# Another order of pieces, banks and engine queues up to the first scores of a Flamingo block

**Trace summary.** How to read it: one execution, slowest core, us unless ns; L and a number is a source line. 1 busy time by engine, 2 the same in 40 slices (tenths; PEclk the granted TensorE clock), 3 DMA queues, 4 the chain that set the end, 5 groups by cost and what they waited for, 6 DMA issues and landing times. The chain is left out here.

```text
span 295.8 us, 4232 instructions; the slowest of 8 cores (289.1 to 295.8 us)
## 1 busy us (share of the span) xinstructions
PE 270.1 (91%) x1397; PEld 196.0 (66%) x1397; DVE 199.7 (67%) x433; ACT 189.0 (64%) x409; POOL 146.7 (50%) x146
## 2 busy tenths in 40 slices
PE   8789987999999999999988999988889988999993
PEld 3467865778878878776766888776677655643461
DVE  0679986578385575855646369799486677964574
ACT  1477936677577485756542655779797677942563
POOL 0037699998778769769421538582610003202201
PEclk9999999999999999999999999999999999996999
DMA  5999661612140322403079639996842230000001
GB/s 92 286 286 270 225 203 39 188 60 100 44 142 11 134 60 83 144 19 123 0 192 301 219 113 292 268 312 179 258 143 71 60 120 1 2 0 3 0 0 71
DMA packets 8581, 37.82 MB, mean 128 GB/s; under 512 B 1136, under 2 KB 2544, under 8 KB 4976
## 3 DMA queue, kind: packets, MB, share of 16 engines
q1 hardware_dynamic: 8560, 37.56, 41.3%
HBM read 37.03 MB, written 0.52 MB: 127 GB/s over the span
## 5 line engine op out<-in xcount | busy, mean ns | idle before, releaser
L415 POOL TENSOR_TENSOR w_lo<-raw,w_hi 128x512 fp32r<-128x512 f32 x50 | 67.1, 1352 | 21.8 <-ACT w_hi L1231 21.8
L139 PE MATMUL bank<-w_hi,nt_hi 128*128 128x512 f32 x112 | 45.5, 406 | 1.5 <-DVE h L1778 0.9
L140 PE MATMUL bank<-w_hi,nt_lo 128*128 128x512 f32 x112 | 44.2, 395 | 0.0
L141 PE MATMUL bank<-w_lo,nt_hi 128*128 128x512 f32 x112 | 44.2, 395 | 0.0
L1231 ACT ACTIVATE w_hi<-raw 128x2048 fp32r<-128x2048 f32 x14 | 26.9, 1918 | 6.0 <-PE bank L141 5.9
L1292 ACT ACTIVATE prob<-bank,nmax 128x384 f32<-128x384 f32 (+1 forms) x32 | 20.1, 633 | 9.8 <-DVE nmax L1669 9.8
L139 PEld LDWEIGHTS bank<-w_hi,nt_hi 128*128 128x128 f32 x112 | 21.1, 188 | 7.0 <-DVE h L1778 1.4
L525 POOL TENSOR_TENSOR rstd<-ve,minus_half 128x1 f32<-128x1 f32 x6 | 3.6, 594 | 43.2 <-DVE ve L1580 43.2
L141 PEld LDWEIGHTS bank<-w_lo,nt_hi 128*128 128x128 f32 x112 | 21.0, 187 | 5.1
L140 PEld LDWEIGHTS bank<-w_hi,nt_lo 128*128 128x128 f32 x112 | 21.0, 188 | 4.5
L548 POOL TENSOR_SCALAR prob<-prob,rsum 128x384 f32<-128x384 f32 (+1 forms) x32 | 20.1, 638 | 4.9 <-DVE rsum L1674 4.8
(11 more groups left out here) (239 smaller groups left out, 710.6 us busy)
## 6 DMA issues: line engine op xcount, KB each, us to landing
raw<-in_weights SPq DMA_DIRECT2D x18, 1024.0 KB, 6.5
raw<-in_weights SPq DMA_DIRECT2D x8, 512.0 KB, 10.7
raw_late<-in_weights SPq DMA_DIRECT2D x4, 1024.0 KB, 7.8
raw_b<-in_weights SPq DMA_DIRECT2D x2, 1024.0 KB, 12.2
raw<-in_weights SPq DMA_DIRECT2D x4, 256.0 KB, 9.2
raw_d<-in_weights SPq DMA_DIRECT2D x1, 1024.0 KB, 10.1
raw_a<-in_weights SPq DMA_DIRECT2D x1, 1024.0 KB, 14.1
raw_c<-in_weights SPq DMA_DIRECT2D x1, 1024.0 KB, 17.2
```

The lines of the kernel that those rows point to most:

```text
L139: pe.matmul(out, wh, xh, start=(start and k == 0), stop=False)
L140: pe.matmul(out, wl, xh, start=False, stop=False)
L141: last = pe.matmul(out, wh, xl, start=False, stop=(stop and k == len(terms) - 1))
L415: eng.tensor_tensor(lo_of(name)[:, own, :], raw4(name)[:, own, :], hi_of(name)[:, own, :].bitcast(F32), ALU.subtract).then_inc(w_second_po ...
```

**Old kernel.**

| | before |
|---|---|
| median of 3 runs | 297.62 us (296.48 to 302.43) |
| profiled execution | 297.65 us |
| span of its slowest core (the others 289.1 to 294.4 us) | 295.8 us |
| TensorE busy | 270.1 us (91%) |
| VectorE, ScalarE, GpSimd busy | 199.7 us, 189.0 us, 146.7 us |
| largest group: GpSimd lo parts, 50 | 67.1 us, 1352 ns each |
| 40 to 50 us: TensorE, GpSimd busy | 7.92 us, 9.39 us |
| 60 to 70 us: TensorE, GpSimd busy | 10.00 us, 9.24 us |
| granted TensorE clock | full in the first 200 us, 0.6 in one of the 40 slices near the end |

**Computes.**

```python
q = rms_norm(layernorm(x) @ wq); k = rms_norm(layernorm(x) @ wk); v = layernorm(x) @ wv   # 16 / 4 / 4 heads of 128
k_ctx = rms_norm(ctx @ wk_ctx); v_ctx = ctx @ wv_ctx
q, k = rope(q), rope(k)                       # own keys are turned, context keys are not
k_full = concat([k_ctx, k]); v_full = concat([v_ctx, v])    # 256 + 256 keys
scores = q @ k_full.T / sqrt(128) + mask      # causal over the own keys
x = x + tanh(g_xattn[0]) * (softmax(scores) @ v_full) @ wo
```

**Change tried.** The context values move behind the own keys, q0 moves to the second place in the order of the pieces. The own values are projected within unit 0, and all `keep_started` calls go. Keys and turned keys get banks of their own. The lo parts of vc and v go to GpSimd, the first two of q1 to VectorE; only kc is still loaded and awaited in parts. On ScalarE the hi parts of q1 and o0 move into unit 0. GpSimd's queue ahead of its loop over the units still ends with the four lo parts of o0. The diff, cut:

```diff
-SPLIT_PIECES = ["kc", "vc", "k", "q0", "v", "q1", "o0", ...
+SPLIT_PIECES = ["kc", "q0", "k", "vc", "v", "q1", "o0", ...
-EARLY = {"kc": 4, "vc": 2, "k": 2, "q0": 2, "v": 2}
+EARLY = {"kc": 4, "q0": 2, "k": 2, "vc": 2, "v": 2}
+ARRIVES_IN_PARTS = "kc"
-SHARED = {"kc": ((DVE, 1),) * 4, "vc": ((DVE, 2),) * 2, "k": ((DVE, 2),) * 2, "q0": ((DVE, 2),) * 2,
-          "v": ((DVE, 2), (POOL, 1), (POOL, 1))}
+SHARED = {"kc": ((DVE, 1),) * 4, "q0": ((DVE, 2),) * 2, "k": ((DVE, 2),) * 2, "vc": ((POOL, 1),) * 4, "v": ((POOL, 1),) * 4,
+          "q1": ((DVE, 2), (POOL, 1), (POOL, 1))}
...
-    K, V, KT, T0 = B[0:2], [B[2], B[6], B[7], B[2]], B[4:6], B[4:6]
+    K, V, T0 = [B[6], B[7], B[0], B[1]], [B[2], B[6], B[7], B[2]], B[4:6]
+    KT = [B[4], B[5], B[5], B[4]]
...
# GpSimd
         keys(0)
+        query_tables()
+        query_factors(0)
         keys(1)
         key_tables()
-        query_tables()
+        second_part(pool, "vc", 0)
+        second_part(pool, "vc", 1)
+        add_queries(0)
+        second_part(pool, "vc", 2)
+        second_part(pool, "vc", 3)
         keys(2)
         keys(3)
+        second_part(pool, "v", 0)
+        add_keys(2)
         second_part(pool, "v", 1)
+        add_keys(3)
         second_part(pool, "v", 2)
-        add_keys(2)
-        query_factors(0)
-        add_keys(3)
-        second_part(pool, "q1", 0)
-        add_queries(0)
+        query_factors(1)
+        second_part(pool, "v", 3)
         second_part(pool, "q1", 1)
+        add_queries(1)
         second_part(pool, "q1", 2)
-        query_factors(1)
-        second_part(pool, "q1", 3)
         second_part(pool, "o0", 0)
-        add_queries(1)
         second_part(pool, "o0", 1)
         second_part(pool, "o0", 2)
         second_part(pool, "o0", 3)
...
# TensorE, the order after the change
#   context_keys(0) to (2), tokens(0), context_keys(3), tokens(1), project(0, 0), project(0, 1),
#   own_keys(0), turn_keys(0), own_keys(1) to (3), context_values(0), turn_keys(1), turn_queries(0),
#   context_values(1) to (3), project(1, 0), turn_keys(2), project(1, 1), before_scores(), then:
         for u in range(UNITS):
-            if u == 0: keep_started()
             scores(u, 0)
             scores(u, 1)
-            if u == 1: keep_started()
-            if u == 0: keep_started()
-            if u == 0: keep_started()
-            if u == 0: keep_started()
+            if u == 0: turn_keys(3)
+            if u == 0: own_values(0)
+            if u == 0: own_values(1)
             if prior: turn_probs(u - 1, 0)
...
             scores(u, 2)
+            if u == 0: own_values(2)
             scores(u, 3)
+            if u == 0: own_values(3)
             if ahead: project(u + 2, 0)
...
# ScalarE: before, first_of("q1"), first_of("o0") and open_gates() stood ahead of the loop
             exps(u, 0)
             exps(u, 1)
+            if u == 0: first_of("q1")
...
             exps(u, 2)
             if u + 1 < UNITS: keep_queries(u + 1)
...
             exps(u, 3)
+            if u == 0: keep_values(2)
+            if u == 0: keep_values(3)
+            if u == 0: first_of("o0")
             if u + 2 < UNITS: square(u + 2)
+            if u == 0: open_gates()
             if prior: keep_output(u - 1)
             first_of(pieces_at[u])
...
# VectorE, in unit 0
-            if 1 <= u and u + 1 < UNITS: rotate(u + 1)
+            if u + 1 < UNITS: rotate(u + 1)
+            if u == 0: second_part(dve, "q1", 0)
...
+            if u == 0: split_values(2)
+            if u == 0: split_values(3)
```

More of the change, by code:

```diff
@@ L47 @@
 PIECE = 4 * 512
-SPLIT_PIECES = ["kc", "vc", "k", "q0", "v", "q1", "o0", "q2", "o1", "q3", "o2", "o3",
+SPLIT_PIECES = ["kc", "q0", "k", "vc", "v", "q1", "o0", "q2", "o1", "q3", "o2", "o3",
                 "g0", "u0", "g1", "u1", "g2", "u2", "g3", "u3", "d0", "d1", "d2", "d3"]
@@ L55 @@
                              "w21", "w22", "w23"]
[L58 removed]
+POOL_SECOND = {"o0", "q2", "o1", "q3", "o2", "o3", "g0", "u0", "g1", "g2", "g3", "u3", "d0", "d3"}
 ACT_SECOND = {"w20", "w21", "w22", "w23"}
 LAST_EARLY = ORDER.index("u1")
[L61 removed]
+EARLY = {"kc": 4, "q0": 2, "k": 2, "vc": 2, "v": 2}
+ARRIVES_IN_PARTS = "kc"
 DVE, POOL = "dve", "pool"
[L63 to L64 removed]
+SHARED = {"kc": ((DVE, 1),) * 4, "q0": ((DVE, 2),) * 2, "k": ((DVE, 2),) * 2, "vc": ((POOL, 1),) * 4, "v": ((POOL, 1),) * 4,
+          "q1": ((DVE, 2), (POOL, 1), (POOL, 1))}
 RAW_LATE, RAW_A, RAW_B, RAW_C, RAW_D = 3, 4, 5, 6, 7
@@ L323, in build @@
     turned_cos, turned_sin = [by_cos[:], x_odd[:, 0, :]], [by_sin[:], x_odd[:, 1, :]]
+    KEYS_IN = {TT: 1, TT + 1: 0}
+    mask_at = qt[1][:, 0, :]
     sem = nc.alloc_semaphore
@@ L336, in build @@
     w_second_pool = sem("w_second_pool")
-    part_arrived = {(name, j): sem(f"{name}_part{j}_arrived") for name in EARLY for j in range(EARLY[name] - 1)}
+    part_arrived = [sem(f"{ARRIVES_IN_PARTS}_part{j}_arrived") for j in range(EARLY[ARRIVES_IN_PARTS] - 1)]
     part_hi = sem("part_hi")
@@ L475, in load_parts @@
             n, parts = position(name), EARLY[name]
[L476 to L479, removed]
+            to = raw_at(n)
             for j in range(parts):
                 cols = slice(j * PIECE // parts, (j + 1) * PIECE // parts)
-                arrived = w_arrived[to] if j == parts - 1 else part_arrived[name, j]
+                arrived = w_arrived[to] if j == parts - 1 else part_arrived[j]
                 sp.dma_start(raw[to][:, cols], io["weights"][n, :, cols]).then_inc(arrived, 16)
@@ L487, in _ @@
         sp.dma_start(x_even[:], x_in).then_inc(x_arrived, 16)
-        load_parts("vc")
         sp.dma_start(ident[:], io["c_ident"]).then_inc(ident_arrived, 16)
+        load_piece(1)
         sp.dma_start(kw[:], io["L0_xattn_k_norm_w"].partition_broadcast(P)).then_inc(kw_arrived, 16)
-        load_parts("k")
+        load_piece(2)
+        sp.dma_start(qw[:], io["L0_xattn_q_norm_w"].partition_broadcast(P)).then_inc(qw_arrived, 16)
         sp.dma_start(k_cos[:], io["c_cos_tok"]).then_inc(angles_arrived, 16)
         sp.dma_start(k_sin[:], io["c_sin_tok"]).then_inc(angles_arrived, 16)
[L494 to L497, removed]
+        load_piece(3)
+        sp.dma_start(mask_at, io["c_diag_mask"]).then_inc(mask_arrived, 16)
+        load_piece(4)
         load_piece(5)
@@ L534, in add_keys @@
             pool.wait_ge(KT_full, i - 1)
-            pool.tensor_tensor(kn[i % 2][:], turned_cos[i % 2], turned_sin[i % 2], ALU.add).then_inc(kn_done, 1)
+            pool.tensor_tensor(kn[i % 2][:], turned_cos[KEYS_IN[i]], turned_sin[KEYS_IN[i]], ALU.add).then_inc(kn_done, 1)
         def query_factors(u):
@@ L558, in query_tables @@
         def query_tables():
+            pool.wait_ge(angles_arrived, 2 * 16)
             pool.wait_ge(qw_arrived, 16)
@@ L694, in context_values @@
         def context_values(k):
+            if k == 0:
+                pe.wait_ge(sq_done, 1)
+                pe.wait_ge(kn_done, 1)
             project_both("vc", V[0:2], V_full, k)
@@ L699, in own_keys @@
                 pe.wait_ge(nt_done, TT)
-                pe.wait_ge(sq_done, TT)
-                pe.wait_ge(kn_done, TT)
-            project_both("k", K[0:2], K_full, k)
+            project_both("k", K[2:4], K_full, k)
         def own_values(k):
             if k == 0:
+                pe.wait_ge(kn_done, TT)
                 pe.wait_ge(v_done, 1)
@@ L714, in turn_keys @@
             pe.wait_ge(kn_done, i + 1)
-            pe.wait_ge(nt_done, min(i + 1, TT))
-            after(pe, kt_done, i - 1)
+            pe.wait_ge(*((nt_done, 1), (nt_done, 2), (kt_done, 2), (q_done, 1))[i])
             for hd in range(HKV):
-                last = pe.transpose(KT[i % 2][:, hd * P:(hd + 1) * P], kn[i % 2][:, hd * P:(hd + 1) * P], ident[:])
+                last = pe.transpose(KT[i][:, hd * P:(hd + 1) * P], kn[i % 2][:, hd * P:(hd + 1) * P], ident[:])
             last.then_inc(KT_full, 1)
@@ L724, in bank_freed @@
             if e < 0:
-                return pe.wait_ge(kt_done, 2 * TT)
+                return pe.wait_ge(kt_done, 1 if event == ("q", 0) else TT + 1)
+            if e == 0:
+                pe.wait_ge(kt_done, 2 * TT)
             if turned[e][0] == "p":
@@ L737, in project @@
             if half == 0:
+                pe.wait_ge(nt_done, qb + 1)
                 after(pe, q_mul, u)
@@ L758, in scores @@
                 pe.wait_ge(q_done, u + 1)
+                pe.wait_ge(kt_done, TT + min(u, 1) + 1)
             after(pe, exp_done, s - 1)
@@ L780, in values @@
                 after(pe, ot_done, u)
+                if u == 0:
+                    pe.wait_ge(v_done, 2 * TT)
             own = slice(g * HD, (g + 1) * HD)
@@ L802, in warm_up @@
                 pe.matmul(Q[:], junk[:, 0, :], junk[:].rearrange("p h d -> p (h d)"), start=True, stop=True)
[L804 to L808, removed]
         def before_scores():
-            pe.wait_ge(kt_done, 2 * TT)
+            pe.wait_ge(k_mul, TT)
+            pe.wait_ge(sq_done, 2 * TT)
```

(138 more changed lines are left out.)

1 line of the change is left out of this document (removed).

**Estimate beforehand.** The front was taken as bound by TensorE's in-order queue and the chain feeding it; 297.6 + 8 (pause) + 2 (later queries) + 1 (lower clock) = 308.6 us, predicted as 308.5 us, between 303 and 314 us.

**Outcome.** Change in run time: +3.7%.

The changed kernel takes 310.54 us (median of 4 runs, 307.33 to 320.75), and the kernel before took 300.02 us in the runs beside it. In some executions the cores of a die show a lower granted clock and take longer, and the ratios of this text compare executions without that. The ratio is 1.037 (95% interval 1.029 to 1.045): slower by 11 us. The profiled execution took 307.33 us, its slowest core 305.5 us.

The account below looks back on a forecast made before the run.

Parts of the forecast that it names:

- The chain to the turn: Unit 0: o0's late first part, four second parts, then scaling end at 66.2 us against the turn's 58.09: 8 us.
- What lies behind is not given back: Units after the pause: they keep TensorE full, so nothing gives the idle time back.
- The clock, about 1 us: After TensorE's pause at the turn: a lower clock costs about 1 us more.
- What unit 0 gives back, about 4 us: Unit 0: its holes and fillers return about 4 us of the about 5.7 us that the own values need.
- One queue was named: GpSimd in unit 0: it makes all four second parts of o0 before scaling the probabilities, 8 us later.
- The front: Ahead of unit 0: the start of the projections, now waiting for q0, costs nothing beyond the 2 us.
- its 2 us: Front and unit 0: unit 1's queries and the projection of unit 2 come some 2 us later than before.
- 8 us of pause: Ahead of the turn of unit 0's probabilities: 8 us later, with TensorE idle for most of it.

**Why the prediction was right, and where its sum was not.**

Below, o0 is the first piece of the output weights; "first scores" are the start of a unit's scores on TensorE; the turn is the transposition of unit 0's probabilities; a ratio is to the kernel before.

**The main cause.** ScalarE made o0's hi part inside unit 0 instead of ahead of it, and GpSimd and ScalarE, which work in written order, both had work on o0 in front of something that TensorE needed. With that move alone made in the kernel before (and GpSimd's sum of unit 1's queries put ahead of o0, as in the changed kernel), the time rose by about 6 us (ratio 1.021, interval 1.006 to 1.037), and the way from unit 1's to unit 2's first scores went from 11.1 to 18.8 us. The whole change brought it to 19.9 us. So the one move makes 7.7 of these 8.8 us.

**The smaller part.** The rest, about 5 us with that wide interval, is put down to the own values' new place. Behind unit 0's first scores they lengthen the way to unit 1's from 8.4 to 12.6 us, 4.2 us more, and taken from ahead of them they let the first scores start only 2.7 us earlier in the mean of the cores and 0.9 us on the latest. This is argued from the traces and not shown: no run moved the own values alone.

**The chain to the turn: right in its links, too long by its end.** The prediction ran o0's hi part, four lo parts and the scaling behind the copy of unit 1's queries, ended at 66.2 us plus 2 us for the later queries, and put the turn 8 us later plus 2. Measured on the profiled cores: the queries were copied 2.0 us later, the scaling ended at 67.9 us, and the turn started at 66.37 us instead of 58.09 us, with TensorE idle for 6.42 us. That is 8.3 us and not 10: the prediction set the end of the scaling against the start of the turn, but each head is turned when it is scaled, and the turn started 0.73 us into the scaling's 2.27 us. Unit 1's third head, the next work of TensorE, came 9.2 us later.

**What lies behind is not given back: right.** From unit 2's first scores to the end it takes 225.5 us before and 225.3 us after, in the mean of the cores.

**The clock, about 1 us: the cause right, the size 1.7 us.** In 60 to 70 us the granted clock was 0.63, and behind the idle time matmuls of 512 columns started 0.43 us apart instead of 0.23 us, the lower level of 1.2 GHz. From unit 1's third head to unit 2's first scores it took 9.2 us instead of 7.5 us. With 26 filler matmuls in the idle time the clock stayed full, yet from unit 0's to unit 2's first scores only 0.7 us were won: TensorE then waited 0.97 us for the bank of unit 2's queries, which took up part of what the faster matmuls gained. The Trainium skill ("TensorE: Matmul & The Clock Gate", What's actually happening) states two levels of the clock, 1.2 and 2.4 GHz, of which the lower one is that of an idle TensorE. The two spacings and the full clock with the fillers agree.

**What unit 0 gives back, about 4 us: wrong, this is the step that failed.** The prediction put the first scores at 46 us, 1.8 us earlier than before, added 5.7 us for the own values, took off 4 us for the fillers and waits that they replace, and still said 2 us later; by these terms nothing would come later. Measured: the first scores came 2.3 us earlier on the profiled core (45.50 against 47.76 us), and unit 0 took 12.6 us instead of 8.4 us up to unit 1's first scores, with 5.8 us of own values and 0.4 us of turned keys in it. So it gave back 2.0 us, not 4, and unit 1's first scores came 2.0 us later. The net was right by luck.

**One queue was named, two were held.** The prediction had the scaling on GpSimd wait, and nothing else. With the scaling put ahead of o0's lo parts, the turn came 14.3 us behind the first scores instead of 20.9 us, yet the kernel kept a ratio of 1.022: ScalarE had o0's hi part and then q2's in front of unit 1's exponentials, and the first of these came so late that TensorE waited 3.46 us. With the hi part moved up as well, GpSimd's four lo parts, 5 us, held unit 2's queries, and TensorE waited 2.84 us for them (ratio 1.024, not told apart from 1.022). With the lo part on VectorE, its maxima came later and the wait for the exponential grew from 1.67 to 2.92 us (ratio 1.015). Each step moved the wait to the next queue; where o0 could go without one was not found here.

**The front.** The prediction counted it into its 2 us and did not foresee its spread. The first scores come at 42.0 us on the earliest core and at 47.5 us on the latest (before: 46.0 to 48.4 us). The late ones wait for q0 and k: the hi part of k starts at 24.55 us on the latest core and at 19.03 us on the earliest, and up to 48 us TensorE waited 3.6 us for lo parts on VectorE and 2.2 us for the split tokens on the latest, 0.3 and 0.5 us on the earliest (all its waits: 8.3 against 4.8 us). From 20 to 35 us the granted clock of the latest was 0.66 to 0.84, that of the earliest 1.00. A time that is the slowest core's gets 0.9 us of the 5.8 us of work that was moved away. Loading q0 and k in halves gave 1.015 against 1.024, but no earlier first scores in the trace, so whether an earlier arrival would win this back is open; the removed fillers were not tried by themselves.

**The total.** 308.6 us was added up from 297.6 us, 11 us more, as 8 us of pause, 2 us and 1 us of clock; the ratio 1.037 is 11 us. On the profiled cores these parts are 7.2, 2.0 and 1.7 us, 10.9 us up to unit 2's first scores: the pause was put too high and the clock too low, and the two errors cancel by luck.

**What to carry to other kernels.**

When a piece of work moves later in one engine's queue, look up every instruction that stands behind it and behind its users, on every engine, and ask which of them the bottleneck waits for; work that nobody needs for another 14 us (o0's was first used at 79.78 us, and the scaling that it held began at 65.64 us) can hold up a chain that is needed at once. When one such wait is removed and the time hardly moves, look for a second queue held by the same item before giving the cause up. With a metric of the slowest core, read a gain on all cores: work taken from ahead of a load's arrival shortens only the cores whose load is early.

**What the hardware showed beyond that.**

**The cores of a pair did not get their weights at the same time.** In the changed kernel the first scores of cores 0 and 1 start at 46.5 and 42.7 us, of 2 and 3 at 42.0 and 45.5, of 4 and 5 at 47.5 and 44.1, of 6 and 7 at 43.1 and 46.2 us: one of each two is 3.1 to 3.9 us ahead, and which one changes from run to run. The Trainium skill ("HBM Reference", Specifications (TRN2)) states that two cores share one memory domain and its bandwidth; that these are those pairs, and that this is the reason, no run here shows.

**GpSimd's products over 256 columns took 1.72 us beside VectorE's and 0.74 us without.** The kernel before, beside VectorE's lo parts, two of which ran side by side with these rows and took 1.75 and 1.77 us, after one of 1.21 us; then the changed kernel:

```profile
26.11 1.72 POOL L555 TENSOR_TENSOR qt<-k_sin,kw 128x256 f32<-128x256 f32 x1
27.80 1.72 POOL L561 TENSOR_TENSOR q_cos<-k_cos,qw 128x256 f32<-128x256 f32 x1
```

```profile
26.72 0.74 POOL L563 TENSOR_TENSOR q_sin<-k_sin,qw 128x256 f32<-128x256 f32 x1
...
30.65 0.74 POOL L556 TENSOR_TENSOR qt<-k_cos,kw 128x256 f32<-128x256 f32 x1
```

The Trainium skill ("SBUF — State Buffer", Who interferes with whom) states that a VectorE instruction with two inputs in SBUF contends with a GpSimd instruction that reads SBUF. VectorE's lo parts have two such inputs, and the rows agree: both engines took longer side by side.
